# w_v in column halves behind x's first two tiles, low parts ahead of the angles, weights contiguous by piece, and new orders on every engine

## What was changed

- Loads: both of x's first tiles, then w_v's first piece; the gating pieces move up, the linear ones back.
- w_v's two pieces hold column halves (output columns 0 to 255 and 256 to 511) instead of contraction halves. `va.0` and `va.1` multiply the first half, `v.0` and `v.1` the second; `v.2` and `v.3` do both at once, with a moving operand of two stretches.
- The w_qkv and w_proj pieces lie contiguous in memory, each (128, 1024); before, a row of a piece was half of a longer row.
- Angles and tables come behind x's tiles and behind w_v's low parts. The sum with epsilon moves from GpSimd to VectorE. `x8` waits for `xl` instead of `xl` for `x8`.
- Dummy matmuls 15, 8 and 6 instead of 17 and 18, the last group ahead of `va.0`.
- Six ffn jobs instead of eight ahead of the attention, and new orders on all four engines.

```diff
 ORDER = {
     "sp": (
-        "xload.0 identload.0 load.204 xload.1 load.205 xload.2 xload.3 load.100 load.0 load.202 load.1 "
-        "decload.0 maskload.0 load.101 load.102 load.200 load.103 load.2 load.104 load.3 load.4 load.5 "
-        "load.203 load.105 load.201 load.6 load.300 load.7 load.301 load.8 load.9 load.106 load.10 load.11 "
-        "load.12 load.13 load.14 load.107 load.15 store.0 store.1 store.2 store.3 "
+        "xload.0 identload.0 xload.1 load.204 xload.2 load.205 xload.3 load.0 load.202 load.1 load.2 load.200 "
+        "decload.0 maskload.0 load.100 load.3 load.4 load.201 load.5 load.6 load.101 load.203 load.7 load.8 "
+        "load.102 load.103 load.9 load.104 load.10 load.11 load.12 load.300 load.13 load.105 load.301 "
+        "load.106 load.14 load.15 load.107 store.0 store.1 store.2 store.3 "
     ),
     "pe": (
-        "warm.0 xt.0 warm.1 xt.1 v.0 xt.2 v.1 xt.3 v.2 ffn.0 k.0 ffn.1 k.1 q.0 ffn.2 q.1 ffn.3 v.3 k.2 ffn.4 "
-        "k.3 ffn.5 q.2 ffn.6 q.3 ffn.7 score.0 kt.0 ffn.8 kt.1 ffn.9 kv.0 new.0 kt.2 ffn.10 score.1 ffn.11 "
-        "kt.3 ffn.12 kv.1 old.1 kt.4 new.1 ffn.13 score.2 ffn.14 kt.5 ffn.15 old.2 kv.2 new.2 proj.0 score.3 "
-        "lin.0 old.3 lin.1 new.3 lin.2 proj.1 lin.3 proj.2 proj.3 "
+        "warm.0 xt.0 warm.1 xt.1 warm.2 va.0 xt.2 va.1 v.0 xt.3 v.1 v.2 ffn.0 k.0 ffn.1 q.0 k.1 q.1 ffn.2 q.2 "
+        "ffn.3 q.3 k.2 ffn.4 v.3 k.3 ffn.5 score.0 kt.0 ffn.6 kt.1 ffn.7 new.0 kv.0 ffn.8 kt.2 score.1 ffn.9 "
+        "kt.3 ffn.10 kv.1 old.1 kt.4 new.1 ffn.11 score.2 ffn.12 kt.5 ffn.13 old.2 kv.2 new.2 ffn.14 score.3 "
+        "ffn.15 proj.0 old.3 new.3 lin.0 proj.1 lin.1 lin.2 proj.2 lin.3 proj.3 "
     ),
     "act": (
-        "w_high.204 tables.0 x8.0 xh.0 w_high.205 x8.1 xh.1 vtok.0 xh.2 x8.2 w_high.202 vtok.1 xh.3 x8.3 "
-        "vtok.2 gate.0 gelu.0 up.0 w_high.200 cast.0 gate.1 up.1 gelu.1 cast.1 gate.2 gelu.2 up.2 cast.2 "
...
-        "up.13 cast.13 gate.14 gelu.14 up.14 ktok.5 gate.15 cast.14 gelu.15 up.15 cast.15 yhi.2 ffnev.0 "
-        "tanh.0 ffnev.1 tanh.1 yhi.3 ffnev.2 tanh.2 ffnev.3 tanh.3 "
+        "xh.0 w_high.204 xh.1 w_high.205 xh.2 x8.0 w_high.202 xh.3 x8.1 x8.2 x8.3 vtok.0 tables.0 gate.0 "
+        "vtok.1 up.0 gelu.0 w_high.200 w_high.201 gate.1 gelu.1 up.1 up.2 gate.2 cast.0 w_high.203 gelu.2 "
+        "vtok.2 up.3 gate.3 gate.4 cast.1 gelu.3 cast.2 vtok.3 gelu.4 up.4 cast.3 gate.5 up.5 cast.4 "
...
+        "yhi.2 gate.14 up.14 gelu.14 cast.12 up.15 gate.15 gelu.15 cast.13 cast.14 cast.15 yhi.3 ffnev.0 "
+        "tanh.0 ffnev.1 tanh.1 ffnev.2 tanh.2 ffnev.3 tanh.3 "
     ),
     "dve": (
-        "bn.0 angles.0 norm.0 bn.1 w_low.204 xl.0 norm.1 bn.2 w_low.205 bn.3 norm.2 xl.1 scale.100 norm.3 "
-        "scale.0 xl.2 round.0 round.100 w_low.202 scale.1 xl.3 round.1 decay.0 scale.101 scale.102 round.101 "
-        "round.102 mul.0 rotk.0 w_low.200 act.0 scale.103 mul.1 round.103 scale.2 act.1 scale.104 round.2 "
-        "round.104 scale.3 rotq.0 scale.4 round.3 round.4 mul.2 scale.5 rotk.1 rotq.1 act.2 scale.105 round.5 "
...
-        "st.12 st.13 st.14 st.15 gated.0 out.0 gated.1 ylo.3 gated.2 out.1 gated.3 out.2 out.3 "
+        "bn.0 norm.0 bn.1 xl.0 norm.1 bn.2 w_low.204 norm.2 xl.1 bn.3 w_low.205 norm.3 scale.0 xl.2 round.0 "
+        "xl.3 angles.0 w_low.202 scale.1 round.1 scale.2 decay.0 w_low.200 rotk.0 scale.3 scale.100 rotq.0 "
+        "mul.0 scale.4 w_low.201 round.2 scale.5 round.100 scale.6 round.4 rotq.1 round.3 mul.1 act.0 rotk.1 "
...
+        "act.14 act.15 ylo.3 gated.0 gated.1 gated.2 out.0 out.1 out.2 gated.3 out.3 "
     ),
...
+SPLIT = [n for kind, n in steps("pe") if kind == "va"]
 ROTATED = [s for s in steps("dve") if s[0] in ("rotq", "rotk")]
-WARM = (17, 18, 0, 0, 0)
+WARM = (15, 8, 6, 0, 0)
 
...
                     if n >= PROJ:
-                        src = w_proj[:, (n - PROJ) * PIECE:(n - PROJ + 1) * PIECE]
+                        src = w_proj[n - PROJ]
                     elif n >= QKV:
-                        src = w_qkv[(n - QKV) // 2][:, (n - QKV) % 2 * PIECE:((n - QKV) % 2 + 1) * PIECE]
+                        src = w_qkv[n - QKV]
                     else:
                         src = w_gating[n] if n < LINEAR else w_linear[n - LINEAR]
                     sp.dma_start(ring[:, i % RING, :], src).then_inc(piece_in[i % RING], 16)
@@ -326,8 +327,6 @@
             pool.wait_ge(ln_expo, 1)
             for kind, n in steps("pool"):
                 if kind == "rstd":
-                    pool.wait_ge(ln_aggr, n + 1)
-                    nc.gpsimd.tensor_scalar(var_eps[:, n:n + 1], mv[:, n, 1:2], EPS, None, ALU.add).then_inc(ln_eps, 1)
                     pool.wait_ge(ln_eps, n + 1)
                     nc.gpsimd.tensor_tensor(rstd[:, n:n + 1], var_eps[:, n:n + 1], expo[:, :], ALU.pow).then_inc(ln_rstd, 1)
 
@@ -347,7 +346,8 @@
                     nc.scalar.activation(cosT[:, :, :], turns[:, :, :], ACT.Sin, bias=halfpi[:, 0:1], scale=-2 * PI_CLAMP
                                          ).then_inc(tables, 1)
                 if kind == "x8":
-                    act.wait_ge(xt_done, n + 1)
+
+                    act.wait_ge(xl_ready, n + 1)
                     nc.scalar.activation(x8[:, n, :, :], x_ps[n].rearrange("p (k n) -> p k n", k=KB), ACT.Copy, saturate=False
                                          ).then_inc(x8_ready, 1)
...
                     nc.vector.bn_aggr(mv[:, n, :], stats[:, n, :]).then_inc(ln_aggr, 1)
+                    dve.wait_ge(ln_aggr, n + 1)
+                    nc.vector.tensor_scalar(var_eps[:, n:n + 1], mv[:, n, 1:2], EPS, None, ALU.add).then_inc(ln_eps, 1)
                 if kind == "norm":
                     dve.wait_ge(ln_rstd, n + 1)
                     nc.vector.tensor_scalar(xn[:, n, :], xin[:, n, :], mv[:, n, 0:1], rstd[:, n:n + 1], ALU.subtract, ALU.mult
@@ -461,7 +463,6 @@
                 if kind == "xl":
 
                     dve.wait_ge(xh_ready, n + 1)
-                    dve.wait_ge(x8_ready, n + 1)
                     ps = x_ps[n].rearrange("p (k n) -> p k n", k=KB)
                     nc.vector.tensor_tensor(x_lo[:, :, n * P:(n + 1) * P], ps, x_hi[:, :, n * P:(n + 1) * P].bitcast(F32), ALU.subtract
...
                 bank, before = job(kind, n)
                 if before > 0:
                     pe.wait_ge(job_free[bank], before)
+                elif bank >= 2:
+
+                    pe.wait_ge(x8_ready, bank - 1)
                 return job_ps[bank], job_done[bank]
 
             for kind, n in steps("pe"):
@@ -596,21 +600,24 @@
                             ins = nc.tensor.matmul(ps, heads_of(w, which)[:, n, kb, :], xx[:, kb, :],
                                                    start=kb == 0 and m == 0, stop=kb == KB - 1 and m == 2)
                     ins.then_inc(done, 1)
-                if kind == "v":
-                    pieces = (QKV + 2 * V, QKV + 2 * V + 1)
-                    if n == 0:
-                        for piece in pieces:
-                            pe.wait_ge(wh_ready[piece - QKV], 1)
+                if kind in ("va", "v"):
+                    halves = (0,) if kind == "va" else (1,) if n in SPLIT else (0, 1)
+                    pieces = [QKV + 2 * V + half for half in halves]
+                    for piece in pieces:
+                        pe.wait_ge(wh_ready[piece - QKV], 1)
                     pe.wait_ge(xl_ready, C if JOBS[0][0] != "v" else n + 1)
-                    ps, done = bank_of(kind, n)
+                    ps, done = bank_of("v", n)
+                    first, size = halves[0] * DIM // 2, len(halves) * DIM // 2
                     for m, (xx, w) in enumerate([(x_hi, wh), (x_lo, wh), (x_hi, wl)]):
-                        if w is wl and n == 0:
+                        if w is wl:
                             for piece in pieces:
                                 pe.wait_ge(low_ready, LOW_DONE.index(piece) + 1)
                         for kb in range(KB):
-                            ins = nc.tensor.matmul(ps, xx[:, kb, toks], w[:, V, kb * DIM:(kb + 1) * DIM],
-                                                   start=kb == 0 and m == 0, stop=kb == KB - 1 and m == 2)
-                    ins.then_inc(done, 1)
+                            moving = w[:, V, :].rearrange("p (s k n) -> p s k n", s=2, k=KB)[:, halves[0]:halves[-1] + 1, kb, :]
+                            ins = nc.tensor.matmul(ps[:, first:first + size].rearrange("p (s n) -> p s n", s=len(halves)),
+                                                   xx[:, kb, toks], moving, start=kb == 0 and m == 0, stop=kb == KB - 1 and m == 2)
+                    if kind == "v":
+                        ins.then_inc(done, 1)
                 if kind == "ffn":
                     if n == 0:
                         pe.wait_ge(x8_ready, C)
@@ -724,14 +731,16 @@
     as_np = np.asarray
     w = as_np(L0_attn_w_qkv)
     w_qk = w[:2 * DIM].reshape(2, G, P, KB, P).transpose(0, 4, 1, 3, 2).reshape(2, P, KB * DIM)
```

(6 more changed lines are left out.)

## The program it belongs to

```python
xn = layernorm(x)                                   # x: (8, 512, 512) f32
q, k, v = split(xn @ w_qkv.T)                       # 16 heads of 32, rotated: [t*cos, t*sin]
# lightning attention, chunks of 128, for each head:
scores = (qi @ ki.T) * diag_decay
o = scores @ vi + (qi * q_decay) @ state
state = block_decay * state + (ki * k_decay).T @ vi
s = o @ w_proj.T
# FFN in float8_e4m3 operands, hidden 2048:
act = gelu(xn @ w_gating[0]) * (xn @ w_gating[1])
g = silu(act @ w_linear)
out = x + s * g
```

## Where the time went without the edit

| | |
|---|---|
| time, 3 runs | 127.7, 129.24, 130.97 us; median 129.24 |
| the profiled execution | 127.12 us; span of its slowest core 125.2 us |
| spans of the 8 cores | 123.4 to 125.2 us |
| PE / PEld busy | 118.4 us (95%) / 77.3 us (62%) |
| DVE / ACT / POOL busy | 91.6 us (73%) / 64.6 us (52%) / 6.5 us (5%) |
| shares of the chain that ended last | PE 87%, DMA 6%, ACT 3%, DVE 1%, SPq 1% |
| of it, DMA of a w_qkv piece | 6% |
| dummy matmuls | 35, 9.2 us busy |
| mean granted clock | 0.996 to 1.000 |

### Profiler output for the unedited kernel

How to read it: one execution, slowest core, us unless ns; L and a number is a source line. 1 busy time by engine, 2 the same in 40 slices (tenths; PEclk the granted TensorE clock), 3 DMA queues, 4 the chain that set the end, 5 groups by cost and what they waited for, 6 DMA issues and landing times.

```text
span 125.2 us, 2992 instructions; the slowest of 8 cores (123.4 to 125.2 us)
## 1 busy us (share of the span) xinstructions
PE 118.4 (95%) x1239; PEld 77.3 (62%) x1239; DVE 91.6 (73%) x189; ACT 64.6 (52%) x107; POOL 6.5 (5%) x14
## 2 busy tenths in 40 slices
PE   6958599999999999999999999999999999999991
PEld 2333578676856786576584775756588545474891
DVE  1836999999989988899889889776563723424263
ACT  4009647399237838547468977975950032330300
POOL 1303470000000000000000000000000000000000
PEclk9999999999999999999999999999999999999999
DMA  3899998899999988999980000000000002001013
GB/s 102 165 309 411 340 345 236 182 306 319 309 251 277 230 237 220 343 391 270 345 322 14 5 0 0 5 5 3 0 5 5 0 5 84 0 0 59 30 63 105
DMA packets 6781, 19.73 MB, mean 157 GB/s; under 512 B 1008, under 2 KB 1520, under 8 KB 6768
## 3 DMA queue, kind: packets, MB, share of 16 engines
q1 hardware_dynamic: 6480, 19.53, 50.2%
q10 hardware_dynamic: 288, 0.00, 0.1%
HBM read 18.49 MB, written 1.05 MB: 156 GB/s over the span
## 4 chain that ended last, share of the span: by engine, by line
PE 87%; DMA 6%; ACT 3%; DVE 1%; SPq 1%; issue 0%
PE s_ps L596 15%; PE gate_ps L623 11%; PE up_ps L623 11%; PE s_ps L636 6%; DMA ring<-in_w_qkv 6%; PE s_ps L704 6%; PE gate_ps L690 6%; PE up_ps L690 6%; PE kv_ps L611 5%; PE s_ps L678 3%; PE s_ps L670 2%; PE y_ps L704 2%; PE s_ps L611 2%; PE y_ps L611 2%; PE y_ps L596 2%; PE kv_ps L659 2%
## 5 line engine op out<-in xcount | busy, mean ns | idle before, releaser
L623 PE MATMUL gate_ps<-x,wg 128*128 128x512 fp8e4 x64 | 16.5, 381 | 0.0
L623 PE MATMUL up_ps<-x,wg 128*128 128x512 fp8e4 x64 | 16.4, 379 | 0.0
L392 ACT ACTIVATE gate<-gate_ps 128x512 bf16<-128x512 f32 x16 | 9.5, 595 | 8.5 <-PE gate_ps L623 8.5
L401 ACT ACTIVATE act<-up 128x512 f16<-128x512 bf16 x16 | 10.0, 626 | 7.3 <-DVE up L544 7.3
L503 DVE TENSOR_TENSOR st<-s_ps,mask 128x512 int32<-128x512 int32 x16 | 10.5, 684 | 3.9 <-PE s_ps L636 3.9
L550 DVE SCALAR_TENSOR_TENSOR g<-tanh,ffn 128x512 bf16<-128x512 bf16 x4 | 2.8, 692 | 11.3 <-ACT tanh L414 11.3
L623 PEld LDWEIGHTS up_ps<-x,wg 128*128 128x128 f16 x64 | 6.2, 98 | 7.6 <-ACT up L392 0.7
L479 DVE TENSOR_SCALAR wg<-ring 128x1024 f16<-128x1024 f32 x16 | 10.9, 686 | 0.0
L577 PE MATMUL gate_ps<-zero 128*128 128x512 bf16 x35 | 9.2, 424 | 1.2 <-DVE zero L420 1.2
L395 ACT ACTIVATE gate<-gate 128x512 bf16<-128x512 bf16 x16 | 10.1, 629 | 0.4
L365 ACT ACTIVATE wh<-ring 128x1024 fp32r<-128x1024 f32 x6 | 6.3, 1054 | 6.3 <-DMA ring<-in_w_qkv 6.3
(11 more groups left out here) (125 smaller groups left out, 212.2 us busy)
## 6 DMA issues: line engine op xcount, KB each, us to landing
ring<-in_w_gating SPq DMA_DIRECT2D x16, 512.0 KB, 8.1
ring<-in_w_linear SPq DMA_DIRECT2D x8, 512.0 KB, 9.4
ring<-in_w_qkv SPq DMA_DIRECT2D x6, 512.0 KB, 8.8
xin<-in_x SPq DMA_DIRECT2D x4, 256.0 KB, 8.9
ring<-in_w_proj SPq DMA_DIRECT2D x2, 512.0 KB, 8.2
out<-res SPq DMA_DIRECT2D x3, 256.0 KB, 2.0
qdec<-in_qdec SPq DMA_DIRECT2D x1, 256.0 KB, 8.5
kdec<-in_kdec SPq DMA_DIRECT2D x1, 256.0 KB, 12.0
```

The lines of the kernel that those rows point to most:

```text
L392: nc.scalar.activation(buf[:, n % GU_RING, :], ps[:, :], ACT.Copy, scale=1.0 / F8).then_inc(ready, 1)
L401: nc.scalar.activation(act8[:, n, :], up[:, n % GU_RING, :], ACT.Copy, scale=F8).then_inc(act_f16, 1)
L623: ins = nc.tensor.matmul(ps[:, :], wg8[:, n, i, kb, :], x8[:, :, kb, :], start=kb == 0, stop=kb == KB - 1)
```

## Measured

The edit saved 1.0% of the run time.

The changed kernel takes 126.88 us against 128.38 us of the kernel before run beside it (medians); the ratio is 0.9897, 95% interval 0.9863 to 0.993. Of 128.4 us that is 1.3 us less. The medians are over all executions, while the ratio leaves out those in the chip's slower state. The predicted 127.1 us rested on a gain of 2.1 us.

What follows compares the result with a forecast made beforehand. The prediction took TensorE to bound the kernel, with only the opening able to give time: 2.8 us won, less 0.5 and 0.2 given back, net 2.1; 129.2 - 2.1 = 127.1 us, range 125.2 to 129.2.

Steps and rivals of the forecast that it cites:

- TensorE sets the end, so only the opening can give time: Whole kernel: TensorE's chain runs from the first v job at 14.51 to 122.6 us; only the opening gives about 3 us.
- The second tile's transpose and the first tile's split are done by 10.5: Opening: x_lo of tile 0, before at 13.34, and the second tile's transpose, before at 13.86, both ready by 10.5 us.
- w_v's first piece lands at 9.5 us as before, although more of x goes ahead of it: Opening, loads: the first w_v piece lands around 9.5 us as before and is rounded by 10.6.
- The first v job starts at 10.8 instead of 14.5, 3.7 us earlier: Opening, TensorE: the half v job starts near 10.8 us instead of 14.5, a gain of 3.7 us.
- A v job in halves costs 0.3 us more, two of them 0.6: Opening, TensorE: twelve matmuls of 256 columns estimated at 1.55 us, so 0.3 us more a job, 0.6 in all.
- 0.3 us of idle time for piece two and x's last tiles: Opening, TensorE: waits for w_v's second piece and x's last tiles may leave 0.3 us idle.
- So 2.8 us won in the opening: End of the opening: the first ffn job starts near 21.1 us instead of 23.93, 2.8 us won.
- 0.7 us given back in the middle and before the linear jobs: After the opening: 0.5 us of waits between ffn.1 and ffn.2, with VectorE nearly full, and 0.2 before the linear jobs.
- The strongest way to the slower side, VectorE and the ring setting the pace of the middle: Middle: q, k and ffn jobs wait for rounded pieces; opening gain lost, 1.5 us added, 130.7 us; no separate chance.

## Afterwards

### Why the prediction was right in direction and range, and what it mis-sized

The changed kernel measured 126.88 us, a ratio of 0.9897 to the kernel before or 1.3 us less. **The main cause is an earlier opening: the first ffn job starts 0.8 us earlier on the mean of the cores (22.75 to 21.93; 21.80 in a second profile), because x's second and third tiles land ahead of w_v's later bytes and because TensorE has half v jobs to fill the wait for w_v's second piece.** This is the mean of the cores: the latest core opened no earlier in the first profile (23.77 both before and after) and 1.1 us earlier in the second (22.64). Each of the two is needed, as the kernel now stands: with the half jobs alone undone it took 1.0098 times the kernel before, with the load order alone put back 1.0061 times, each 2.0% more than the changed kernel. The half jobs were undone on another chip; there the kernel with the layout alone put back took 0.9932 times, and the difference is 1.7%. That undoing one part loses more than the whole had won has reasons the traces show. With whole v jobs the other orders, laid out for half jobs, make a q job wait 0.8 us. With the old load order TensorE's clock fell on cores that idled 2.6 to 3.5 us for the second tile; the slowest core was such a core in all 12 executions. Even the cores whose clock held (above 0.99) then took 124.3 us on average, as in the kernel before, against 123.1 us in the changed kernel, so 1.2 us of what the load order is worth is not the clock's.

Step by step:

- *TensorE sets the end, so only the opening can give time.* Right. From the first ffn job to TensorE's end it is 98.8 us before and 98.7 us after on most cores.
- *The second tile's transpose and the first tile's split are done by 10.5.* Right: that transpose starts at 9.5 us on the mean of the cores, 12.85 before.
- *w_v's first piece lands at 9.5 us as before, although more of x goes ahead of it.* This is the first step that failed. Its rounding starts at 8.05 us on the mean of the cores before and at 9.43 after, on the slowest cores at 9.46 and 11.43. 256 KB went ahead of it, and in the first 8 us a core moved 136 to 188 GB/s (windows of all cores), which makes 1.4 to 1.9 us for 256 KB, an estimate. x's third tile, next in the queue, lands 0.6 to 0.7 us behind this piece on six of eight cores (12.07 behind 11.41 on the latest), so the piece delays the tile with it.
- *The first v job starts at 10.8 instead of 14.5, 3.7 us earlier.* It started 1.9 us earlier on the mean of the cores (13.23 to 11.33). On the core that opened last it started at 12.54, 1.7 us later than forecast, and waited 1.21 us for the rounding of w_v's first piece: the step above. On the other seven the piece was rounded 0.1 to 1.9 us before, and the job started when the six dummy matmuls behind the second tile's transpose ended, 1.6 us after that transpose began. The sum had no term for those dummy matmuls.
- *A v job in halves costs 0.3 us more, two of them 0.6.* Too much: 2.87 us against 2.77, 0.2 us in all.
- *0.3 us of idle time for piece two and x's last tiles.* Too little. From the first v matmul to the first ffn job it was 9.5 us before and 10.6 after; 0.2 of the 1.1 us are the halves, 0.9 are waits. What they wait for was missed: the third tile's statistics, power and norm, 3.3 us from landing to transpose, and from there TensorE is full up to the first ffn job, 11.7 us behind the landing on every core.
- *So 2.8 us won in the opening.* It was 0.8 to 0.95 us on the mean of the cores.
- *0.7 us given back in the middle and before the linear jobs.* Not seen on six of eight cores. VectorE, 18.81 of 20 us busy from 40 to 60 us before, was 17.70 after; that this is because fewer ffn jobs stand ahead of the attention is likely, not shown. The other two needed 0.6 to 0.7 us more than those six, in the second profile 0.8 and 1.2 us.
- *The strongest way to the slower side, VectorE and the ring setting the pace of the middle.* Not seen.

The opening was over-estimated by nearly 2 us and the return, on most cores, by 0.7; the two errors partly cancel, and 2.1 us of gain stood against a measured 1.3. That the forecast time of 127.1 us came within 0.2 us of the measured 126.88 is luck: it started from 129.2 us, the median of three executions of the kernel before, and more executions gave 128.38. That the mean opening shows 0.8 to 0.95 of these 1.3 us is as near as one profiled execution of each kernel comes; the time goes by the slowest core, and which core that is changes from one execution to the next.

Of the other parts: with the weights' layout alone put back the kernel took 0.9932 times the kernel before, and w_v's first piece was ready 0.1 us later; no share of the layout is shown. With angles and tables alone put back it took 0.9936 times, about as with the layout put back on the same chip; the third tile's statistics then waited for VectorE and the mean opening came 0.6 us later, a share that the time doesn't resolve. The sum with epsilon moved to VectorE, the new numbers of dummy matmuls and the rest of VectorE's order were not tried alone. Of these the order on VectorE matters most by the traces. Before, the second tile's norm stood behind the low part of w_v's first piece, the third tile's statistics stood behind that norm, and the transpose came 3.9 us behind the second tile's statistics. With the load order alone put back those statistics start as they did before (8.8 us against 9.0), but the transpose comes 2.4 us behind them. How much of the gain is this order's stays open. With the pieces behind x held back until its third tile had landed it took 0.9945 times: the tile landed hardly earlier, so why one core gets it at 8.9 and another at 12.1 us stays open, apart from its place behind w_v's first piece.

### What to carry to other kernels

Where the first transfers bound the opening, moving one of them ahead delays the next by its bytes over the rate of that stretch (here 1.4 us for 256 KB): price each landing in turn. Then look for the event at a fixed distance from which the first full stretch of TensorE starts on every core (here the third tile's statistics); that event, and not the first matmul, says what the opening is worth. Parts of one reordering are not additive: undoing either of two cost 2.0%, where all together had won 1.0 to 1.4%.

### What the runs showed of the hardware

With the old load order put back, three cores on which TensorE idled 2.59, 2.96 and 3.46 us had a mean granted clock of 0.67, 0.58 and 0.50 from 12 to 16 us, a stretch full of work; cores that idled 1.6 and 2.1 us stayed at 1.00. It cost 1.2, 1.0 and 2.3 us up to the first ffn job. The Trainium skill, "TensorE: Matmul & The Clock Gate" (What's actually happening), says that a monitor of how busy the engine was sets its clock to 1.2 or 2.4 GHz; the rows agree (0.50 beside 1.00).

GpSimd's power of 128 values took 0.55 us alone and 1.46 us beside VectorE's subtraction for w_v's low part, though the operand is one element a partition. Timeline of core 7 of the changed kernel:

```profile
7.52 0.55 POOL L331 TENSOR_TENSOR rstd<-var_eps,expo 128x1 f32<-128x1 f32 x1 [1.67 <-DVE var_eps L458]
...
13.11 1.22 DVE L476 TENSOR_TENSOR wl<-ring,wh 128x1024 fp32r<-128x1024 f32 x1
...
13.28 1.46 POOL L331 TENSOR_TENSOR rstd<-var_eps,expo 128x1 f32<-128x1 f32 x1 [5.20 <-DVE var_eps L458]
```

These 0.9 us lie on the path from the third tile's landing to its transpose. The Trainium skill, "GPSIMD Engine Reference" (Key points), says that GpSimd shares its SBUF interfaces with VectorE and contends with VectorE instructions that have two SBUF inputs; the subtraction has two, and these rows agree.

An f32 matmul with fewer columns isn't cheaper in proportion: with a weight load ahead of each, 128, 256 and 512 columns took 108, 119 and 229 to 231 ns (1.30, 1.43 and 2.75 to 2.77 us for twelve). From 256 to 512 the time nearly doubles, so doing a job of 512 columns in two halves cost only 4%; from 128 to 256 it grows by 10%.
